# A 16-head attention layer: its first batch's projections moved to the feed-forward's end, its side work to other engines

## The edit

The first batch's down product, norm, projections and splits come ahead of the second's; the last step of the second batch's quantisation is done by ACT, its third parts by POOL. The first batch's key parts are stored and loaded by POOL's queue, its query parts by SP's, in four runs of terms in place of three, so that the last run needs one part less; SP starts the second batch's stores once the first batch's heads are all there. The depool branch gives up its scan: matrix products with lengths form the segment ends during the feed-forward, POOL builds 0/1 steps, one product sums them, and one DVE operation makes each one-hot matrix. The context's norm moves to the first layer's cross attention (ACT, DVE, POOL). Three tiny activations whose results nothing reads are put where ACT has time. POOL adds beta to x before the attention; the output norm's end takes one operation for a tile in place of one for a tile and one sum over the batch. Small loads share semaphores. The diff, cut to its core:

```diff
-TERM_RUNS = ((5, 1), (3, 2), (0, 3))
+TERM_RUNS = (((5, 1, 0), (3, 2, 1), (0, 2, 1), (2, 1, 2)), ((5, 1, 0), (3, 2, 1), (1, 2, 1), (0, 1, 2)))
...
-            first, n = run
-            for m in range(n):
-                queue.wait_ge(parts_stored[b][m], 2 * 16)
+            first, n, newest = run
+            for m in range(newest + 1):
+                if (b, w) == HEADS_BY_POOL:
+                    queue.wait_ge(keys0_stored[m], 16)
+                else:
+                    queue.wait_ge(parts_stored[b][m], 16 if b == 0 else 32)
...
+        def store_part(queue, b, w, n):
+            queue.wait_ge((s["part1_ready"], s["part2_ready"], s["part3_ready"])[n], 2 * b + w + 1)
+            queue.dma_start(parts_dram[b, w, :, n if w == 0 else 2 - n].rearrange("a d h n -> (d h) a n"),
+                            part[:, w, n, b * S:(b + 1) * S]).then_inc(keys0_stored[n] if (b, w) == HEADS_BY_POOL else parts_stored[b][n], 16)
...
-            for b in range(B):
-                for n in range(3):
-                    for w in range(2):
-                        sp.wait_ge((s["part1_ready"], s["part2_ready"], s["part3_ready"])[n], 2 * b + w + 1)
-                        sp.dma_start(parts_dram[b, w, :, n if w == 0 else 2 - n].rearrange("a d h n -> (d h) a n"),
-                                     part[:, w, n, b * S:(b + 1) * S]).then_inc(parts_stored[b][n], 16)
-                for run in TERM_RUNS:
-                    for w in range(2):
-                        if (b, w) != HEADS_BY_POOL:
-                            load_run(sp, b, w, run, heads_loaded[b])
+            for n in range(3):
+                store_part(sp, 0, 0, n)
+            for run in TERM_RUNS[0]:
+                load_run(sp, 0, 0, run, heads_loaded[0])
+            sp.wait_ge(heads_loaded[0], 2 * NRUN * 16)
+            sp.wait_ge(heads0_by_pool, 2 * NRUN * 16)
+            for n in range(3):
+                for w in range(2):
+                    store_part(sp, 1, w, n)
+            for k in range(NRUN):
+                for w in range(2):
+                    load_run(sp, 1, w, TERM_RUNS[w][k], heads_loaded[1])
...
+                if u == 3:
+                    pe.wait_ge(s["len_ready"], 1)
+                    pe.matmul(bank[1][0:SC, 0:B], lhsT=cst("tri", SC)[:, 0:SC], rhs=lens_f[:, :], start=True, stop=True)
+                    pe.matmul(bank[1][0:SC, B:nb], lhsT=cst("ones", SC)[:, 0:SC], rhs=trilens, start=True, stop=True).then_inc(s["cs_psum"], 1)
...
+            pe.wait_ge(s["upd_ready"], 1)
+            pe.matmul(bank[4][0:SC, 0:B * D], lhsT=cst("lmat", SC), rhs=upd[:, :, :], start=True, stop=True).then_inc(s["dep_psum"], 1)
+            pe.wait_ge(s["step_ready"], 2)
+            for b in range(B):
+                pe.matmul(bank[6 + b][0:SC, :], lhsT=ones_bf[:, :], rhs=step[:, b, :], start=True, stop=True).then_inc(s["cum_psum"], 1)
+            def down_products(b):
...
+            pe.wait_ge(loaded["wqkv1"], 144)
+            down_products(0)
+            project_q1(0)
+            down_products(1)
+            pe.wait_ge(s["onehot_ready"], 2)
+            project_v1(0)
+            project_q1(1)
+            project_v1(1)
             pe.wait_ge(s["vpad_ready"], 4)
-            pe.wait_ge(s["upd_ready"], 1)
-            pe.matmul(bank[1][0:SC, 0:B * D], lhsT=cst("lmat", SC), rhs=upd[:, :, :], start=True, stop=True).then_inc(s["dep_psum"], 1)
-            pe.wait_ge(s["dep_ready"], 1)
-            for b in range(B):
-                pe.wait_ge(s["hit_ready"], b + 1)
-                pe.matmul(bank[b][0:SC, :], lhsT=ones_bf[:, :], rhs=bhit[:, b, :], start=True, stop=True).then_inc(s["cnt_psum"], 1)
-            pe.wait_ge(s["cnt_read"], 2)
+            pe.wait_ge(s["resid1_ready"], 4)
...
+            act.activation(unread[:, 0:2], clips[:, :], ACT.Silu)
...
+            act.activation(unread[:, 2:4], clips[:, :], ACT.Sqrt)
+            act.wait_ge(s["dep_psum"], 1)
+            copy(depool[:, :, :], bank[4][0:SC, 0:B * D].rearrange("p (b d) -> p b d", b=B)).then_inc(s["dep_ready"], 1)
+            def quantised(c):
+                last = act.activation(hq[:, c, S:2 * S], hf[:, c, S:2 * S], ACT.Identity, bias=cst("unmagic"))
+                if c == NFC - 1:
+                    last.then_inc(s["hq_ready"], 1)
...
+            deviation(3, 0)
+            act.wait_ge(s["rounded_ready"], 1)
+            quantised(0)
+            quantised(1)
+            copy_yT(3, 0)
+            quantised(2)
+            first_parts(0)
+            second_parts(0)
+            deviation(3, 1)
+            act.activation(unread[:, 4:6], clips[:, :], ACT.Exp)
+            copy_yT(3, 1)
+            first_parts(1)
+            second_parts(1)
...
+                if t == 1:
+                    pool.wait_ge(loaded["wqkv1"], 144)
+                    for b in range(B):
+                        pool.tensor_scalar(upd[:, b, :], ctx_sb[:, b, 0:D], csum[:, b:b + 1], BCOEF, ALU.mult, ALU.mult)
+                    link(pool.tensor_scalar(win[:, :], win[:, :], gres[:, 0:1], None, ALU.mult))
+                elif t == 2:
+                    pool.tensor_tensor(upd[:, :, :], upd[:, :, :], ginit[:, :].unsqueeze(1).to_broadcast([SC, B, D]),
+                                       ALU.mult).then_inc(s["upd_ready"], 1)
...
+            pool.wait_ge(s["ends_ready"], 1)
+            link(pool.tensor_scalar(wraps, ends, 0.0, float(S), ALU.is_le, ALU.mult))
...
+            for b in range(B):
+                pool.tensor_scalar(step[:, b, :], cst("iota_l", SC), begin[:, b:b + 1], valid[:, b:b + 1], ALU.is_ge,
+                                   ALU.mult).then_inc(s["step_ready"], 1)
+            for n in range(3):
+                store_part(pool, 0, 1, n)
+            for run in TERM_RUNS[1]:
+                load_run(pool, 0, 1, run, heads0_by_pool)
+            def add_beta(b):
+                xs = x[:, TB * b:TB * (b + 1), :]
+                pool.wait_ge(y_ready, 3 * NT + TB * (b + 1))
+                pool.tensor_tensor(xs, xs, beta[:, :].unsqueeze(1).to_broadcast([P, TB, D]), ALU.add)
+            add_beta(0)
+            for w in range(2):
+                pool.wait_ge(s["part2_ready"], 2 + w + 1)
+                pool.tensor_tensor(part[:, w, 2, S:2 * S], resid[:, w, S:2 * S], part[:, w, 1, S:2 * S],
+                                   ALU.subtract).then_inc(s["part3_ready"], 1)
+            add_beta(1)
...
+            quantise(hq[:, :, 0:S], hf[:, :, 0:S], act_sc[:, 1, 1:2]).then_inc(s["hq_ready"], 1)
+            h1 = hf[:, :, S:2 * S]
+            link(dve.tensor_scalar(h1, h1, act_sc[:, 1, 1:2], QMAX, ALU.mult, ALU.min))
...
+            add_down(0)
+            dve.tensor_scalar(h1, h1, -QMAX - 1.0, MAGIC, ALU.max, ALU.add).then_inc(s["rounded_ready"], 1)
+            norm_rows(3, 0)
+            for b in range(B):
+                dve.wait_ge(s["cum_psum"], b + 1)
+                dve.scalar_tensor_tensor(onehot[:, b, :], bank[6 + b][0:SC, :], 1.0, cst("place", SC).to_broadcast([SC, S]), ALU.max,
+                                         ALU.is_equal).then_inc(s["onehot_ready"], 1)
+            residual(0, 0)
+            residual(0, 1)
+            third_part(0)
+            third_part(1)
+            add_down(1)
             norm_rows(3, 1)
-            for b in range(B):
-                h = slice(b * S, (b + 1) * S)
-                for w in range(2):
-                    dve.wait_ge(s["part1_ready"], 2 * b + w + 1)
-                    dve.tensor_tensor(resid[:, w, h], bank[2 + 2 * b + w], part[:, w, 0, h], ALU.subtract).then_inc(s["resid1_ready"], 1)
-                for w in range(2):
-                    dve.wait_ge(s["part2_ready"], 2 * b + w + 1)
-                    dve.tensor_tensor(part[:, w, 2, h], resid[:, w, h], part[:, w, 1, h], ALU.subtract).then_inc(s["part3_ready"], 1)
-            dve.wait_ge(s["cstd_ready"], 1)
-            link(dve.reciprocal(csum[:, :], csum[:, :]))
-            for b in range(B):
-                link(dve.tensor_scalar(upd[:, b, :], ctx_sb[:, b, 0:D], csum[:, b:b + 1], BCOEF, ALU.mult, ALU.mult))
-                last = dve.tensor_tensor(upd[:, b, :], upd[:, b, :], ginit[:, :], ALU.mult)
-            last.then_inc(s["upd_ready"], 1)
-            dve.wait_ge(s["dep_psum"], 1)
-            dve.tensor_copy(depool[:, :, :], bank[1][0:SC, 0:B * D].rearrange("p (b d) -> p b d", b=B)).then_inc(s["dep_ready"], 1)
-            dve.tensor_scalar(win[:, :], win[:, :], gres[:, 0:1], None, ALU.mult).then_inc(s["wing_ready"], 1)
-            for b in range(B):
-                link(dve.tensor_scalar(onehot[:, b, :], cst("iota_l", SC), bidx[:, 0, b:b + 1], None, ALU.is_equal))
-                dve.scalar_tensor_tensor(bhit[:, b, :], cst("iota_l", SC), bidx[:, 1, b:b + 1], onehot[:, b, :], ALU.is_equal,
-                                         ALU.add).then_inc(s["hit_ready"], 1)
-            for b in range(B):
-                dve.wait_ge(s["cnt_psum"], b + 1)
```

(99 more changed lines are left out.)

92 lines of the change are left out of this document (32 added, 60 removed).

## What the kernel has to compute

```python
x = x + _L0_attn_ref(_layernorm(x), ...)
x = x + _L0_xattn_ref(ctx_2048, _layernorm(x), ...)
x = x + _L0_ffn_ref(_layernorm(x), ...)      # h = fake_quant(silu(gate) * up); h @ fake_quant(w_down)
x = x + _L1_attn_ref(_layernorm(x), ...)
x = x + _L1_xattn_ref(_layernorm(x), ctx_2048, patch_lens, ...)
x = x + _L1_ffn_ref(_layernorm(x), ...)

def _L1_attn_ref(x, Wq, Wk, Wv, ln_gamma, ln_beta):
    q, k, v = heads(x @ Wq.T), heads(x @ Wk.T), heads(x @ Wv.T)      # 16 heads of 8
    attn = softmax(einsum('bqhd,bkhd->bhqk', q, k) * scale * dist_w, axis=-1)
    out = einsum('bhqk,bkhd->bqhd', attn, v).reshape(b, s, e)
    return (out - mean(out)) * rsqrt(var(out) + 1e-05) * ln_gamma + ln_beta

# in _L1_xattn_ref (depool is the decayed running sum of the normed context)
bidx = cumsum(patch_lens, axis=1) - 1
boundary_mask = zeros((bsz, seqlen)).at[arange(bsz)[:, None], bidx].set(1)
plug = clip(cumsum(boundary_mask, axis=1) - 1, 0, plen - 1)
depool_out = depool[arange(bsz)[:, None], plug]
```

## Where the time went without the edit

| | before |
|---|---|
| time, median of 3 runs | 411.12 us (410.61 to 412.23) |
| the profiled execution: time / span | 412.21 us / 410.4 us |
| PE, DVE busy over the span | 82%, 77% |
| granted PE clock, 104 to 120 us / 120 to 143 us / 143 to 155 us | 0.61 / 0.50 / 0.78 |
| granted PE clock, 155 to 163 us / 170 to 278 us | 0.50 / 1.00 |
| 143 to 155 us: PE / DVE busy; DMA share, rate | 5.93 / 8.82 us; 0.84, 169 GB/s |
| 155 to 163 us: PE / DVE busy; DMA share, rate | 2.57 / 7.79 us; 0.78, 172 GB/s |
| 170 to 240 us: PE / DVE / ACT / POOL busy | 70.00 / 66.36 / 56.34 / 45.42 us |

### One profiled run, no edit

One profiled execution on the slowest core, in us unless ns is written; L12 is line 12 of the kernel. 1 busy time (PEld: TensorE's weight loads), 2 busy tenths in 40 slices (PEclk: granted clock), 3 DMA queues, 4 the chain that ended last, 5 costly groups with the idle time before them and its releaser, 6 DMA issues.

```text
span 410.4 us, 6694 instructions
## 1 busy us (share of the span) xinstructions
PE 338.1 (82%) x2333; PEld 213.3 (52%) x2333; DVE 317.7 (77%) x883; ACT 208.3 (51%) x380; POOL 113.7 (28%) x84
## 2 busy tenths in 40 slices
PE   8979875972432753999999999997769899999996
PEld 3423453651202321676666756664554445555996
DVE  5898886797589779899999999986951867555664
ACT  4677535554340332888787877784254344432000
POOL 5600002330000022666657576570013111100000
PEclk9999999897555585999999999999557999999999
DMA  8200000000000188980000000000000000000001
GB/s 244 78 1 2 0 2 0 1 2 2 0 0 0 39 161 171 149 251 3 0 3 1 2 2 2 2 2 1 2 0 0 0 2 1 0 2 0 2 2 51
DMA packets 10935, 12.11 MB, mean 30 GB/s; under 512 B 1580, under 2 KB 9751, under 8 KB 10519
## 3 DMA queue, kind: packets, MB, share of 16 engines
q1 hardware_dynamic: 10247, 10.68, 10.7%
q0 software_dynamic: 224, 0.79, 1.1%
q10 hardware_dynamic: 432, 0.23, 0.2%
HBM read 9.59 MB, written 2.10 MB: 28 GB/s over the span
## 4 chain that ended last, share of the span: by engine, by line
PE 65%; DVE 23%; ACT 7%; issue 3%; DMA 1%; POOL 1%; DVEq 0%; ACTq 0%
PE psum L740 14%; PE psum L641 14%; PE psum L753 7%; PE psum L656 7%; PE psum L631 4%; PE psum L404 2%; PE psum L722 2%; PE psum L601 2%; PE psum L415 2%; PE psum L361 2%; PE psum L434 2%; DVE y L1111 2%; ACT big L972 1%; DVE stats L1094 1%; PE psum L762 1%
## 5 line engine op out<-in xcount | busy, mean ns | idle before, releaser
L1071 POOL TENSOR_SCALAR ring<-ring,tmax 128x512 f32<-128x512 f32 x48 | 74.8, 1566 | 51.5 <-DVE tmax L1387 51.5
L1387 DVE CUSTOM_DVE_ANT_0 ring<-psum,const 128x512 f32<-128x512 f32 x128 | 80.6, 686 | 3.8 <-PE psum L631 3.8
L972 ACT ACTIVATE big<-psum 128x512 f32<-128x512 f32 x128 | 69.3, 593 | 15.5 <-PE psum L641 14.1
L641 PE MATMUL psum<-const,ring 128*128 128x128 f32 x512 | 67.6, 282 | 0.0
L641 PEld LDWEIGHTS psum<-const,ring 128*128 128x128 f32 x512 | 56.3, 143 | 14.2 <-issue 9.8
L740 PE MATMUL psum<-big,arena 128*128 128x512 f32 x128 | 60.3, 609 | 1.8 <-DVE big L1458 1.8
L1020 ACT ACTIVATE sg<-psum 128x512 f32<-128x512 f32 x32 | 19.1, 597 | 40.0 <-PE psum L740 38.9
L740 PEld LDWEIGHTS psum<-big,arena 128*128 128x128 f32 x128 | 23.3, 195 | 23.6 <-issue 23.5
L805 ACT ACTIVATE big<-psum 128x512 f32<-128x512 f32 (+3 forms) x34 | 21.7, 642 | 20.1 <-PE psum L570 8.7
L656 PE MATMUL psum<-big,vpad 128*32 128x256 f32 x512 | 30.9, 382 | 0.5 <-ACT big L972 0.5
L964 ACT ACTIVATE ring<-ring,tmax 128x512 f32<-128x512 f32 x32 | 23.1, 722 | 16.3 <-DVE tmax L1387 16.3
(11 more groups left out here) (242 smaller groups left out, 552.5 us busy)
## 6 DMA issues: line engine op xcount, KB each, us to landing
arena<-in_w SPq DMA_DIRECT2D x2, 1024.0 KB, 14.9
qk_parts<-arena SPq DMA_DIRECT2D x12, 128.0 KB, 5.4
big<-qk_parts SPq DMA_DIRECT2D x6, 192.0 KB
big<-qk_parts SPq DMA_DIRECT2D x6, 128.0 KB
x<-in_x SPq DMA_DIRECT2D x2, 256.0 KB, 3.5
out_x<-x SPq DMA_DIRECT2D x2, 256.0 KB, 2.3
const<-in_const SPq DMA_DIRECT2D x1, 486.5 KB
wqkv<-in_wqkv SPq DMA_DIRECT2D x2, 192.0 KB, 4.0
```

Source lines behind the costliest of these rows:

```text
L641: last = pe.transpose(bank[4 + i % 3][:, k * P:(k + 1) * P], tw[:, i % 8, k * P:(k + 1) * P], ident)
L972: act.activation(pT[:, pair % 2, i % 2, :, (j // 2) * P:(j // 2 + 1) * P], bank[4 + i % 3].rearrange("p (k n) -> p k n", k=4), ACT.Exp, sc ...
L1071: pool.tensor_scalar(tw[:, i % 8, :], tw[:, i % 8, :], tmax[:, i % 8:i % 8 + 1], None, ALU.subtract).then_inc(s["shifted_pool"], 1)
L1387: dve.tensor_tensor_reduce(out=tw[:, i % 8, :], in0=bank[i % 4], in1=cst("dist")[:, at:at + S], scale=1.0, scalar=-3.0e38, op0=ALU.mult, o ...
```

## On the chip

About level: a run takes 0.5% more time than it did.

The changed kernel takes 414.51 us (median of 13 runs, 410.89 to 418.81) where the kernel before takes 411.83 us (409.52 to 412.70). The ratio is 1.005, 95% interval 1.0028 to 1.0073: slower by half a per cent. Three executions of the changed kernel, 417.06 to 418.81 us, are in a slow state, count in its median and not in the ratio, and one of them, of 417.37 us (span 415.5 us), is the profiled one, so what is read from it overstates the typical difference.

What follows compares the result with a forecast made beforehand. It took the kernel as bound, where the change acts, by a chain of small steps at half PE clock. Terms: 5.8 - 0.7 + 1.4 - 0.5 = 6.0 us off 411.1, so 405.1 us, range 401.5 to 408.5.

Steps and rivals of the forecast that it cites:

- the transfer term: Ahead of the attention: the first batch's 2.3 MB of stores and loads take about 13.5 us at 170 GB/s, 137.5 to 151 us.
- The sum: Whole kernel: 5.8 - 0.7 + 1.4 - 0.5 = 6.0 us off 411.1 us, so 405.1 us.
- ACT's and POOL's extra steps in the cross attention: Cross attention: the extra steps cost perhaps 0.5 us.
- The first batch's last part: Ahead of the attention: stored about 3 us earlier, as its norm no longer waits behind the second batch's product at 132.95 us.
- The engines' own term: Attention's start: second batch's engine work, product at about 140 us, ends near 152.5; first maximum near 153.7 for 159.58, 5.8 us.
- the scans left the chain: Attention's start: DVE's depool work, with scans ending just before the first maximum at 159.58 us, shrinks.
- the feed-forward lost its table load: Feed-forward: ACT's 1.28 us table load leaves the chain, about 0.5 us of DVE work comes in; 0.8 us gained.
- the output norm's two additions of 0.7 us: Output norm: the sum of 0.69 and 0.70 us leaves the chain for each batch, 1.4 us gained.
- A start gained is kept: Attention: from 170 to 240 us PE is never idle, so an earlier start is kept.
- The danger named: Attention's start: more, shorter transfers and POOL's queue land heads near 162 us, not 158.76; about 413.5 us; slower had chance 0.04.
- POOL's lateness for the first shifts: Attention's start, part of the danger named: POOL, busy issuing, delays the first shifts too; no separate size given there.
- Both branches: Attention's start: DVE's depool work (to 159.58 us) and the first batch's head transfers (to 158.76 us) must shrink, and both do.

## Afterwards

### Why the prediction was wrong

I forecast 405.1 us, 401.5 to 408.5; it took 414.5 us, with a ratio of 1.005.

- **Main cause: the first batch's transfers did not land earlier, but later, and they and not the engines set the start.** The step that failed is the transfer term: 2.3 MB at 170 GB/s, 13.5 us, from 137.5 to 151 us, after which the second batch's engine work was to set the start. In the changed kernel's profile the stores began at 139.82 us and the heads had landed at 162.75 us: 22.9 us for 2.36 MB. PE stood 8.70 us for them, while ACT's last copy had ended at 156.0 us. With the last two of the four transfers of each half left out, PE no longer waited for them and the kernel took 411.33 us, though that edit itself put the projections 2.05 us later. The kernel before needed 19.7 us for the same bytes (138.90 to 158.6 us), so its own trace spoke against 13.5 us: a mean rate over 143 to 155 us, in part the second batch's stores, was used for a sequence of waits, stores and loads whose end is narrow.
- **Of the 22.9 us about 4 come from the finer cut.** The loads of each half go in transfers of 8, 16, 16 and 8 rows of 8 KB in place of 8, 16 and 24. With three put back alone, in both batches, the kernel took 411.95 us, 0.9999 of the kernel before, and the heads landed at 159.0 us. With four runs and all transfers on SP's queue the landing was late as well (161.3 us, ratio 1.0073); SP's queue with three runs gave 158.7 us and 0.997. The traces show where it comes from: over the last 48 rows the kernels with four runs have 8 rows under way at once, those with three have 12. From last part to landing the finer cut costs 4.1 us by the first pair, 3.2 us with SP's queue, and 1.6 us where the side work is moved too (there the queue differs as well).
- The Trainium skill, page "DMA: Bandwidth & Descriptors", section "Why a DMA increments its semaphore by 16 and not by 1", says that a transfer is spread over the largest number of engines, at most 16, that divides its slowest dimension on both sides. By that rule 8 rows use 8 engines and 24 rows use 12; the rows counted at once, 8 and 12, agree. Which engine took which row is not in the traces. How long one row takes varies from kernel to kernel (0.64 to 0.92 us with 8 at once) and was not isolated; with it the same four transfers landed 16.3 us after the last part in one kernel and 19.1 us in another.
- **Second cause: the small work moved forward was not free.** The sum has 0.5 us for ACT's and POOL's extra steps in the cross attention, with no row behind it; they cost 2.0 us there, and the exponential of the clips, which the sum does not have, 0.7 us more. Moved behind the features' norms, it brought a table load of 1.28 us in front of the feature scale (18.45 for 17.45 us). The squares and root of the context's norm hold ACT for 1.3 us at the head of the cross attention; PE's low clock then falls on the eight products behind them (1.89 for 1.07 us), and the second tile's shift on POOL comes 2.74 us late in all. With this work placed elsewhere, and the transfers cut as in the changed kernel, it took 410.74 us, ratio 0.9966, 0.8% under the changed kernel. That POOL and ACT have idle time there did not make it free: the chain passes through ACT at that moment.
- **The first batch's last part was not earlier.** I forecast about 3 us; it was formed at 143.6 us, against 143.3. The 2.74 us above are 1.39 us at the first step behind the feed-forward's old table load (113.53 for 112.14 us), as the load is gone. Two operations of 0.22 and 0.23 us come in on DVE. POOL's two steps of 0/1 take 2.57 us each, which the sum did not price, and the product that sums them holds PE until 129.15 us, 0.9 us after the quantised values are ready. The rounding of the second batch, 1.1 us, now stands in front of the first batch's norm, where before the second batch's product of 0.65 us stood.
- **The engines' own term was too short as well.** I had the second batch's product on DVE at about 140 us and the end at 152.5 us; they came at 143.54 and 156.0 us. A first maximum 0.6 us behind the scores would have stood near 156.7 us (an estimate from these rows), 2.9 us earlier than before and not 5.8, even with the heads there.
- **With both repairs the kernel took 408.10 us, ratio 0.9911** (0.9881 to 0.994): three runs, SP's queue and the side work moved. The rest of the change is thus worth a little under 1%, not the 1.5% forecast; the heads are still the last to come, at 156.2 us, with the engines ready at 153.9.
- Right in the prediction: the scans left the chain and DVE stood idle before the first scores; the feed-forward lost its table load of 1.28 us and gained 0.45 us of DVE work; the output norm's two additions of 0.7 us left the chain. A start gained is kept, except that in some profiles PE stops once in the attention (below). The danger named, late heads near 162 us for 413.5 us, is close to what happened, but partly by luck: it blamed POOL's queue, which was not the cause, and POOL's lateness for the first shifts, which the trace does not show (0.8 us behind the first maximum, 0.7 before), and it did not have the 2.7 us lost earlier.
- Right in size, wrong in worth: under the 11 us of DVE work taken away lay the wait for the heads. With the scores at 158.76 us and the maximum 0.64 us behind them, as in the changed kernel, the maximum could have come at 159.4 us at the earliest, for 159.58. Both branches were named as having to shrink; only one did.

### What to carry to other kernels

Where two branches meet, taking one away is worth the distance to the other, and the other's end has to be computed, not assumed at the mean rate of a busier stage; the kernel before often shows how long the same bytes took from first store to landing. In these traces a transfer's rows along the partitions set how many are moved at once, 8 for 8 rows and 12 for 24: cutting the last, awaited transfers finer so that each can start sooner made the last one land later. And a small operation put into an engine's idle time can still cost, through a table load, a low stretch of PE's clock that falls on a step of the chain, or the slowing of another engine's operation; read what the chain passes at that moment.

### What the runs showed of the hardware that was not expected

- A fill by POOL (two operations of 24x4096 fp32, 3.75 us each) stretched a DVE operation on SBUF from 1.27 to 4.60 us. The Trainium skill, page "SBUF — State Buffer", section "SBUF: two separate sides", describes a port pair that DVE in a fast mode and GpSimd take exclusively, for a whole instruction. That the stretch, 3.3 us, is a little under one fill long is in keeping with it; but the page gives the pair to whichever starts first, and here the DVE operation is recorded 0.02 us ahead of the fill (128.09 and 128.11 us). No run tried this apart, so the cause stays open.
- PE stood still in the middle of the attention for no wait that the profile shows: 2.60 us in the changed kernel, 2.88 us with the early side work placed elsewhere, 1.72 us with two transfers of each half left out, 0.95 us with three transfers a half in place of four, 0.47 us with four and all on SP's queue, none before, none with three on SP's queue and none with that and the side work placed elsewhere. In the changed kernel's chain and in its DMA view from 183.2 to 184.6 us:

```profile
182.96 0.33 PE psum L688
183.30 2.60 issue
185.90 1.93 PE psum L688 x31
```

```profile
q1 hardware_dynamic: 472, 0.48, 102.9%
q8 instruction: 1, 0.02, 5.1%
```

  An instruction block of 16 KB arrives just as PE stops, while the experts' weights fill all DMA engines. Before, by the packets of the trace, blocks came at 175.7 and 182.4 us and PE did not stop. That the late block is the cause is an inference. The stop does not explain the scatter of the times by itself: it is 2.60 us in the changed kernel (scatter 8 us over 13 executions) and none with three transfers a half on SP's queue (1.4 us over 10), but 0.47 us with four on SP's queue, whose times scatter by 7.8 us as well.
- In the cross attention PE's clock falls to its lower level (0.50, 1.2 GHz) in both kernels, but not under the same step. Before, the eight products at 69.52 us took 1.07 us at a granted clock of 0.96, and the next eight, at 72.39 us and off the chain, 1.79 us; in the changed kernel, after a gap of 4.15 us, the first eight took 1.89 us at 0.52, and the next eight, at 75.10 us, 1.08 us.
